# Two-layer fusion transformer, one core: finer steps of the stage ahead of the routing, score buffers and the norms of phi

### What is the reference?

```python
def _L0_tok_ref(x, W0, b0, W1, b1, W2, b2, Wf, bf, idx0, idx1, idx2):
    outs = [_level(x, idx, W, b, p, GP) for idx, W, b, p in Ws]      # gather pixels by idx, then t @ W.T + b
    n_tokens = outs[0].shape[1]
    outs = [outs[0]] + [_interp_linear(o, n_tokens) for o in outs[1:]]
    y = jnp.concatenate(outs, axis=-1)
    return y @ Wf.T + bf

def _L0_attn_ref(x, W_attn, b_attn):                                # 12 heads of 16
    qkv = x @ W_attn + b_attn
    ...
    scores = jnp.einsum('bhqd,bhkd->bhqk', q, k) * scale
    causal = jnp.tril(jnp.ones((T, T), dtype=bool))
    att = jnp.where(causal[None, None], jax.nn.relu(scores), jnp.zeros((), dtype=scores.dtype))
    out = jnp.einsum('bhqk,bhkd->bhqd', att, v)

def _L0_ffn_ref(x, phi, scale, w1, b1, w2, b2):                     # 32 experts, 32 slots each
    xn = _l2norm(x, axis=2)
    phin = scale * _l2norm(phi, axis=0)
    logits = jnp.einsum('bld,des->bles', xn, phin)
    d_w = jax.nn.softmax(logits, axis=-1)
    c_w = jax.nn.softmax(logits.reshape(b, l, E * S), axis=-1)
    slots = jnp.einsum('bld,bles->besd', xn, d_w)
    h = jax.nn.gelu(jnp.einsum('besd,edh->besh', slots, w1) + b1[:, None, :], approximate=False)
    eo = jnp.einsum('besh,ehd->besd', h, w2) + b2[:, None, :]
    return jnp.einsum('bkd,blk->bld', eo.reshape(b, E * S, d), c_w)

h = _L0_tok_ref(...)                                                # (4, 256, 192)
h = jnp.concatenate([h, txt], axis=1)                               # (4, 384, 192)
h = h + _L0_attn_ref(_layernorm(h), ...)
h = h + _L0_ffn_ref(_layernorm(h), ...)
h = h + _L1_attn_ref(_layernorm(h), ...)                            # decay-masked linear attention
h = h + _L1_ffn_ref(_layernorm(h), ...)                             # ternary-quantised weights
return h
```

### What does the change do?

The step list up to the routing is written anew. A product and its eviction are now separate entries (`blend` and `blend_out`, `mix` and `mix_out`, `pair` and `relu`, `floor` or `mask`, and so on), so each engine's order is set by itself. The text projections come ahead of the sums of phi; `qkv` is split into its three parts; `v` of the text and `logits` of tile 1 move earlier, as do the statistics of batches 1 to 3. There are six score buffers, four as before and two that become available when the buffers of the image preparation are read for the last time; each is given out by a plan. The key eviction of two groups goes to DVE, and off-diagonal scores go to ACT (`relu`) or DVE (`floor`). `fuse` gets a bank of its own, and its result is added by DVE with a second pass. The sums of squares of phi are taken as 128x8 (16 products of one column), root, reciprocal and Newton step work on 128x8, and the result is spread again: DVE writes diagonal blocks, two products with ones carry them to all partitions, ACT evicts them. Layer 1 has the same order as before.

```diff
+SLOTS0 = 4
...
     attention = [
-        ("gather", 2, 0, 2), ("gather", 1, 0, 4), ("stats0", 0), ("gather", 1, 4, 8), ("gather", 0, 0, 26),
-        ("split_wa",), ("rows", 2), ("norm0", 0), ("level", 2), ("phi_squares",), ("turn0", 0), ("turn0_h", 0),
-        ("turn0_l", 0), ("fold", 2), ("phi_sums",), ("qkv", 0), ("fold_out", 2), ("qkv_out", 0), ("v", 0),
-        ("rows", 1), ("phi_root",), ("level", 1), ("pair", 0, 2, 2), ("fold", 1), ("pair", 1, 2, 2),
-        ("phi_factor",), ("fold_out", 1), ("mix", 0, 2, 0), ("pair", 2, 2, 2), ("mix", 1, 2, 0),
-        ("join", 0, 2, 0), ("pair", 3, 2, 2), ("mix", 2, 2, 0), ("join", 1, 2, 0), ("blend", 0, 0),
-        ("blend", 1, 0), ("mix", 3, 2, 0), ("join", 2, 2, 0), ("fine", 0), ("own", 0), ("join", 3, 2, 0),
-        ("fuse", 0, 0), ("fuse", 1, 0), ("stats0", 1), ("gather", 0, 26, 32), ("norm0", 1), ("turn0", 1),
-        ("turn0_h", 1), ("turn0_l", 1), ("qkv", 1), ("qkv_out", 1), ("v", 1), ("pair", 0, 0, 0),
...
+        ("gather", 2, 0, 2), ("stats0", 0), ("gather", 1, 0, 3), ("rows", 2), ("rstd0", 0), ("split_wa",),
+        ("gather", 1, 3, 8), ("norm0", 0), ("rows_turn", 2), ("turn0", 0), ("rows_out", 2), ("level", 2),
+        ("turn0_h", 0), ("turn0_l", 0), ("gather", 0, 0, 25), ("phi_squares",), ("rows", 1), ("v", 0),
+        ("level_out", 2), ("qkv", 0, 1), ("v_out", 0), ("qkv", 0, 2), ("qkv_out", 0, 1), ("qkv", 0, 0),
+        ("keys_out", 0), ("rows_turn", 1), ("fold", 2), ("qkv_out", 0, 0), ("rows_out", 1), ("pair", 0, 2, 2),
+        ("fold_out", 2), ("level", 1), ("mask", 0, 2, 2), ("pair", 2, 2, 2), ("level_out", 1), ("fold", 1),
+        ("mask", 2, 2, 2), ("pair", 3, 2, 2), ("fold_out", 1), ("regroup", 0, 0), ("mask", 3, 2, 2), ("blend", 1, 0),
+        ("blend", 0, 1), ("blend", 1, 1), ("blend_out", 1, 0), ("mix", 3, 2, 0), ("blend_out", 1, 1),
+        ("blend_out", 0, 1), ("pair", 1, 2, 2), ("mix_out", 3, 2, 0), ("regroup", 0, 1), ("join", 3, 2, 0),
+        ("mask", 1, 2, 2), ("fine", 0), ("mix", 2, 2, 0), ("fine_out", 0), ("own", 0), ("mix_out", 2, 2, 0),
+        ("join_out", 3, 2, 0), ("join", 2, 2, 0), ("own_out", 0), ("blend", 0, 0), ("join_out", 2, 2, 0),
+        ("fuse", 1, 0), ("blend_out", 0, 0), ("fuse", 0, 0), ("fuse_out", 1, 0), ("phi_sums",), ("fuse_out", 0, 0),
+        ("stats0", 1), ("rstd0", 1), ("mix", 0, 2, 0), ("phi_floor",), ("phi_root",), ("mix", 1, 2, 0),
+        ("gather", 0, 25, 32), ("norm0", 1), ("mix_out", 1, 2, 0), ("phi_factor",), ("turn0", 1),
+        ("mix_out", 0, 2, 0), ("join", 0, 2, 0), ("turn0_h", 1), ("join", 1, 2, 0), ("join_out", 0, 2, 0),
+        ("phi_spread",), ("turn0_l", 1), ("regroup", 1, 0), ("qkv", 1, 2), ("join_out", 1, 2, 0), ("phi_norm",),
+        ("qkv", 1, 1), ("keys_out", 1), ("qkv", 1, 0), ("qkv_out", 1, 1), ("phi_scale",), ("v", 1), ("regroup", 1, 1),
+        ("qkv_out", 1, 0), ("fine", 1), ("v_out", 1), ("pair", 3, 0, 0), ("fine_out", 1), ("pair", 2, 0, 0),
+        ("phi_high",), ("mask", 3, 0, 0), ("own", 1), ("own_out", 1), ("mask", 2, 0, 0), ("phi_low",),
+        ("mix", 3, 0, 0), ("fuse", 0, 1), ("mix_out", 3, 0, 0), ("pair", 0, 0, 2), ("fuse_out", 0, 1), ("stats0", 2),
+        ("join", 3, 0, 0), ("relu", 0, 0, 2), ("fuse", 1, 1), ("pair", 3, 0, 2), ("join_out", 3, 0, 0), ("rstd0", 2),
+        ("fuse_out", 1, 1), ("pair", 1, 0, 0), ("relu", 3, 0, 2), ("norm0", 2), ("turn0", 2), ("mask", 1, 0, 0),
+        ("mix", 2, 0, 0), ("turn0_h", 2), ("mix_out", 2, 0, 0), ("pair", 0, 0, 0), ("turn0_l", 2), ("join", 2, 0, 0),
+        ("stats0", 3), ("qkv", 2, 2), ("mix", 1, 0, 0), ("qkv_out", 2, 2), ("join_out", 2, 0, 0), ("rstd0", 3),
...
             moe += [("slots_out", b - 1)]
-        if u < last:
+        if 0 < u < last:
             moe += [("logits", u + 1)]
         if turns:
             moe += turn(1, b + 1, 0)
@@ -114,30 +132,30 @@
         if turns:
             moe += [("turn", 1, b + 1, 1), ("turn_h", 1, b + 1, 1)]
...
-            if j[0] in fixed:
+            if j[0] in fixed and j[:2] not in (("logits", 0), ("logits", 1)):
                 bank = fixed[j[0]][j[-1]]
...
+def plan_scores(before):
+
+
+    at, free = {}, list(range(SLOTS0))
+    blends = sum(s[0] == "blend" for s in before)
+    for kind, *n in before:
+        if kind == "blend":
+            blends -= 1
+            if not blends:
+                free += [SLOTS0, SLOTS0 + 1]
+        if kind == "pair":
+            at[tuple(n)] = free.pop(0)
+        if kind == "mix":
+            b, qt, part = n
+            free = sorted(free + [at[b, kt, qt] for kt in PARTS[qt, part]])
+    return at
...
             def do_phi_root():
-                act.wait_ge(phi_ss, 2)
-                act.activation(rt, norm_sq, ACT.Sqrt).then_inc(phi_root, 1)
-
-            def do_phi_factor():
-                act.wait_ge(phi_inverse, 1)
-                act.activation(nt, rt, ACT.Square).then_inc(phi_square, 1)
+                await_drain(act, ("phi", 0))
+                act.activation(rt[:, :], ss[:, :], ACT.Sqrt).then_inc(phi_root, 1)
+
+            def do_phi_norm():
+                for v in range(2):
+                    job = ("phi", 1 + v)
+                    p = await_fill(act, job)
+                    drained(act.copy(phi_norm[:, 512 * v:512 * v + 512], p[:, :]), job)
...
+                drained(inst, ("qkv", g, m))
+
+            def do_relu(*n):
+
                 for i in range(HG):
-                    job = ("pair", b, kt, qt, i)
-                    p = await_fill(act, job)
-                    drained(act.activation(att[:, slot(b, kt, qt), i, :], p[:, 0:NG * P], ACT.Relu,
-                                           scale=float(HS) ** -0.5), job)
+                    p = await_fill(act, ("pair", *n, i))
+                    drained(act.activation(scores(*n)[:, i, :], p[:, 0:NG * P], ACT.Relu, scale=float(HS) ** -0.5),
+                            ("pair", *n, i))
 
             def do_mix(*n):
                 p = await_fill(act, ("mix", *n))
@@ -687,7 +735,7 @@
                     await_fill(act, ("join", *mixes[k - 3]))
                 drained(act.copy(oT[:, k % 3, :], p[:, 0:NG * P]), ("mix", *n))
...
-            def do_phi_sums():
-                for v in range(2):
-                    p = await_fill(dve, ("phi", v))
-                    drained(dve.tensor_scalar(norm_sq[:, 512 * v:512 * v + 512], p[:, :], L2_EPS * L2_EPS, None, ALU.max),
-                            ("phi", v))
-                for v in range(2):
-                    await_drain(dve, ("phi", v))
-                dve.nop().then_inc(phi_ss, 2)
-
-            def do_phi_root():
+            def do_phi_floor():
+                p = await_fill(dve, ("phi", 0))
+                drained(dve.tensor_scalar(ss[:, :], p[:, 0:KC], L2_EPS * L2_EPS, None, ALU.max), ("phi", 0))
+
+            def do_phi_factor():
+
+
                 dve.wait_ge(phi_root, 1)
-                dve.reciprocal(rt, rt).then_inc(phi_inverse, 1)
-
-            def do_phi_factor():
-
-
-                dve.wait_ge(phi_square, 1)
-                link(dve.tensor_tensor(nt, nt, norm_sq, ALU.mult))
-                settle()
-                link(dve.tensor_scalar(nt, nt, -0.5, 1.5, ALU.mult, ALU.add))
-                settle()
-                dve.scalar_tensor_tensor(out=norm_sq, in0=rt, scalar=scale_c, in1=nt, op0=ALU.mult, op1=ALU.mult
-                                         ).then_inc(phi_factor, 1)
+                link(dve.reciprocal(rt[:, :], rt[:, :]))
+                settle()
+                link(dve.tensor_tensor(nw[:, :], rt[:, :], rt[:, :], ALU.mult))
+                settle()
+                link(dve.tensor_tensor(nw[:, :], nw[:, :], ss[:, :], ALU.mult))
+                settle()
+                link(dve.tensor_scalar(nw[:, :], nw[:, :], -0.5, 1.5, ALU.mult, ALU.add))
+                settle()
+                link(dve.scalar_tensor_tensor(out=nw[:, :], in0=rt[:, :], scalar=scale_c, in1=nw[:, :], op0=ALU.mult,
+                                              op1=ALU.mult))
+                settle()
+                dve.wait_ge(square_in, 16)
+                dve.tensor_tensor(phi_diag, ident[:, :].unsqueeze(1).to_broadcast([P, KC, P]),
+                                  nw[:, :].unsqueeze(2).to_broadcast([P, KC, P]), ALU.mult).then_inc(phi_spread, 1)
 
...
-            def do_fuse(k, v):
+            def do_regroup(v, k):
+                some = (slice(0, EARLY), slice(EARLY, GP))[k]
+                dve.wait_ge(gathered[0][v][k], 16 * (some.stop - some.start))
+                dve.tensor_copy(r0[:, v, :, some, :].rearrange("p b j f -> p j b f"), g0[:, v, some, :, :]
+                                ).then_inc(regrouped[0], 1)
+
+            def do_blend_out(k, v):
                 p = await_fill(dve, ("y", k, v))
                 drained(dve.tensor_tensor(h[:, 2 * k:2 * k + 2, v, :], p[:, 0:2 * D].rearrange("p (b d) -> p b d", b=2),
                                           bias_row[:, 1, :].unsqueeze(1).to_broadcast([P, 2, D]), ALU.add), ("y", k, v))
+
```

(134 more changed lines are left out.)

143 lines of the change are left out of this document (69 added, 74 removed).

### Where does the old version spend its time?

The page is one execution under the profiler, slowest core; times in us unless marked ns, Lnnn a source line. Parts: engine busy times, 40 slices in busy tenths (PEclk is TensorE's granted clock), DMA queues, the critical chain, the costliest instruction groups (busy, mean ns, idle before and its releaser), DMA issues.

```text
span 504.9 us, 9586 instructions
## 1 busy us (share of the span) xinstructions
PE 435.2 (86%) x3632; PEld 361.9 (72%) x3632; DVE 277.9 (55%) x664; ACT 207.8 (41%) x475; POOL 151.9 (30%) x160
## 2 busy tenths in 40 slices
PE   0796857679896999998899999999998999984887
PEld 0454536367675555554799999999998999974887
DVE  3117732584635787875435433533335456789985
ACT  1325114148772364564443443444341133452341
POOL 6776022040404366767000000000000032245552
PEclk9996767979997999999999999999999999987989
DMA  7800000000400000006078877777740000000002
GB/s 195 226 5 6 2 0 4 1 3 3 190 3 1 0 1 1 0 1 249 14 279 316 285 280 257 262 267 274 266 177 1 1 0 2 1 1 0 1 30 66
DMA packets 13544, 46.34 MB, mean 92 GB/s; under 512 B 3952, under 2 KB 8224, under 8 KB 9408
## 3 DMA queue, kind: packets, MB, share of 16 engines
q1 hardware_dynamic: 12128, 45.19, 25.7%
q0 software_dynamic: 1376, 0.59, 0.9%
HBM read 44.59 MB, written 1.18 MB: 91 GB/s over the span
## 4 chain that ended last, share of the span: by engine, by line
PE 67%; DVE 14%; ACT 8%; issue 7%; DMA 2%; SPq 1%; DVEq 0%; POOL 0%; ACTq 0%
PE ps L1155 23%; PE ps L1433 14%; PE ps L1417 8%; PE ps L1423 5%; PE ps L1347 3%; PE ps L1384 3%; PE ps L1328 3%; ACT att L680 2%; DMA bias_col<-in_scale 2%; DVE att L981 2%; PE ps L1390 2%; DVE hid_h L1118 1%; DVE hid_l L1122 1%; PE ps L1401 1%; ACT q_h L743 1%
## 5 line engine op out<-in xcount | busy, mean ns | idle before, releaser
L1046 DVE TENSOR_TENSOR eok<-ps,eb_s 32x192 f32<-32x192 f32 (+1 forms) x128 | 45.3, 354 | 87.9 <-PE ps L1433 86.5
L725 ACT ACTIVATE hT<-ps,eb_s 128x128 f32<-128x128 f32 x192 | 52.9, 376 | 53.9 <-PE ps L1423 53.8
L1433 PE MATMUL ps<-ew,hT 128*128 128x192 f32 x384 | 70.7, 334 | 0.7 <-ACT hT L725 0.7
L1433 PEld LDWEIGHTS ps<-ew,hT 128*128 128x128 f32 x384 | 61.5, 190 | 4.6 <-ACT hT L725 0.9
L1417 PE MATMUL ps<-slotsT,ew 128*128 128x128 f32 x384 | 48.4, 276 | 1.8 <-DVE slotsT L1033 1.8
L1417 PEld LDWEIGHTS ps<-slotsT,ew 128*128 128x128 f32 x384 | 46.8, 192 | 2.1 <-issue 2.0
L510 POOL DMA_INDIRECT g<-in_x,idx_s x42 | 40.4, 963 | 14.0 <-issue 12.0
L577 POOL MEMSET q_l<- 64x768 f32 x1 | 0.7, 733 | 145.4 <-DVE eok L1046 145.4
L1155 PE MATMUL ps<-eok,cwT 128*128 128x192 f32 x192 | 32.4, 327 | 1.7 <-DVE eok L1046 1.7
L543 POOL TENSOR_TENSOR dw<-ex,sm 128x512 f32<-128x512 f32 x24 | 24.7, 1048 | 28.2 <-DVE sm L1020 28.2
L1328 PE MATMUL ps<-q_s,k_s 32*128 32x128 f32 x576 | 25.2, 312 | 8.9 <-DVE att L981 3.0
(11 more groups left out here) (204 smaller groups left out, 926.9 us busy)
## 6 DMA issues: line engine op xcount, KB each, us to landing
ew<-in_ew SPq DMA_DIRECT2D x32, 1152.0 KB, 5.1
phi_s<-in_phi SPq DMA_DIRECT2D x1, 1024.0 KB, 6.9
out_tokens<-y_out SPq DMA_DIRECT2D x3, 288.0 KB, 2.3
eb_s<-in_eb SPq DMA_DIRECT2D x4, 192.0 KB, 7.7
fw_s<-in_fw SPq DMA_DIRECT2D x1, 768.0 KB, 8.9
g<-in_x,idx_s POOLq DMA_INDIRECT x42, 2.3
wa_s<-in_wa SPq DMA_DIRECT2D x1, 576.0 KB, 4.1
wq_s<-in_wq SPq DMA_DIRECT2D x1, 576.0 KB, 6.4
```

The lines of the kernel that those rows point to most:

```text
L725: inst = act.activation(hT[:, j % 2, P * m:P * m + P], ps[2 * (j % 2) + m // 3][:, P * (m % 3):P * (m % 3) + P], ACT.Gelu, bias=eb1_s[:, b ...
L1046: inst = dve.tensor_tensor(eok[NS * j:NS * j + NS, bass.ds(it, 1), b, :].rearrange("p k d -> p (k d)"), ps[4 + j % 2][NS * b:NS * b + NS, ...
L1433: mm = pe.matmul(ps[4 + e % 2][:, 0:D], hT[:, e % 2, P * m:P * m + P], ew2_s[e % RING][:, m, :], start=(m == 0), stop=(m == NC - 1))
```

### How long did it take before?

| | |
|---|---|
| median of 3 runs | 506.49 us (506.43 to 513.02) |
| profiled execution | 506.75 us, span 504.9 us |
| PE busy | 435.2 us (86%) |
| PEld (weight load) busy | 361.9 us (72%) |
| DVE busy | 277.9 us (55%) |
| ACT busy | 207.8 us (41%) |
| POOL (GpSimd) busy | 151.9 us (30%) |
| chain that ended last | PE 67%, DVE 14%, ACT 8%, issue 7%, DMA 2% |

### Faster or slower?

The edit saved 7.6% of the run time.

The changed kernel took 468.44 us (median of 4, 467.31 to 472.75) against 506.46 us; the ratio is 0.9239, 95% interval 0.9142 to 0.9336. The prediction was 491 us with a range from 480 to 502: the right direction, and less than half of the gain.

The account below looks back on a forecast made before the run. Up to the routing the kernel was taken to be bound by PE's order. Gains of 10.5 + 4 + 2 = 16.5 us, less about 1 us for added DVE work, gave 491 us, range 480 to 502.

Parts of the forecast that it names:

- The place: Room for gain lies ahead of the routing, between 40 and 110 us; behind 160 us the change has nothing to give.
- The idle term: Between 40 and 110 us PE is idle for 21 us; half of it was expected to close, 10.5 us.
- The clock term: In three slow stretches between 40 and 110 us, 11.5 us are at stake at the low clock; perhaps 4 come back.
- The term for phi: Ahead of the text projections, phi sums cost PE 8.2 us; new sums and spread take about 6, saving 2 us.
- The 1 us set against the gain for added work on DVE: DVE's diagonal columns, second pass for `fuse` and some score and key evictions: less about 1 us of gain.
- The path of the sums: The phi sums, 8.2 us of PE ahead of the text projections, stand on the path to the first scores.
- The rival: Early evictions on DVE or ACT stall everything behind; with the low clock, 509 us; no chance of its own given.

### Why was the prediction wrong in size?

The measured 38 us come from PE's idle time ahead of the routing and from the low clock that went with it. Up to the first expert product PE was idle for 51.7 us before and 23.9 us after, and busy for 191.0 and 178.4 us. The waits went because evictions are placed apart from products, because more score buffers allow pairs to run ahead, and because DVE no longer carries a 6.55 us reciprocal. Each part was undone alone and compared with the change by the least run (467.3 us) and, in brackets, by the medians (468.4 us): evictions put back behind their products, 478.4 us, 11.1 lost (13.2); four score buffers in an order mended for them, 479.9 us, 12.6 lost (12.7); the old form of phi's norms, 473.1 us, 5.8 lost (11.6). Undone together they took 498.45 us at least and 506.32 us in the median, so 31.1 lost (37.9), close to the sums of 29.5 (37.4). What remained, PE's new order of products with the moved statistics and the new split of evictions between ACT and DVE, is worth 6 us by a single execution (498.45 against 504.64 us) and nothing by the other three.

- The place was right. The prediction put the room ahead of the routing, and nothing to gain behind. The first expert product came 40.4 us earlier, and the part behind it grew by 1 us.
- The idle term failed. The prediction counted 21 us of idle PE between 40 and 110 us and let half of it close, 10.5 us. Up to the first expert product 27.8 us closed. Both factors were too small. The attention goes on to 162 us, and these lines of the kernel before, which the prediction did not use, hold another 8.9 us of idle PE (busy 41.1 of 50 us):

```profile
110.00:120.00 10.00, 8.55 (x143) 7.47 (x145) 5.84 (x13) 5.26 (x14) 0.00 (x0) 1.00 0.01 3
120.00:130.00 10.00, 8.62 (x234) 7.12 (x234) 4.36 (x15) 9.57 (x21) 3.28 (x1) 1.00 0.01 2
130.00:140.00 10.00, 8.57 (x242) 7.16 (x234) 6.41 (x19) 6.54 (x16) 2.96 (x3) 1.00 0.61 239
140.00:160.00 20.00, 15.37 (x278) 12.29 (x278) 10.89 (x30) 11.36 (x24) 1.59 (x2) 0.87 0.01 3
```

  In the new order almost no idle time is left, 1.15 us in the 80 us behind 40 us. "Half" had no row under it. What could be read was that in the 70 us counted DVE was busy for 40.6 us and ACT for 20.4 us, so that neither engine stood against nearly all of PE's idle time going.
- What PE waited for was not read either. Of the 21 us, 8.7 us in three waits stood ahead of the transposes of normed tokens. What stood ahead of the second of them, in the kernel before (start and duration in us, in brackets the idle time before and what ended it):

```profile
99.91 1.95 DVE L981 SCALAR_TENSOR_TENSOR att<-ps,causal 128x384 f32<-128x384 f32 x4 [0.89 <-PE ps L1328]
...
101.77 0.66 DVE L900 TENSOR_SCALAR xn<-h,mv,rstd 128x192 f32<-128x192 f32 x2
...
102.53 1.09 PE L1252 MATMUL ps<-ident,xn 128*128 128x128 f32 x4 [2.68 <-issue]
```

  PE had no other product placed there while DVE masked four scores and then normed the tokens. The longest, 4.93 us, was the whole chain from the eviction of `h` over statistics, `rstd` on POOL and the norm. In the kernel after PE does not wait for normed tokens between 40 and 120 us.
- The clock term failed in the same way. The prediction gave 4 us of 11.5 us at stake. PE's busy time up to the experts fell by 12.6 us, although the norms add 0.9 us. The granted clock was 0.50 of full speed, the 1.2 GHz level, between 70 and 80 us before, where PE was busy for 4.1 of 10 us. As idle time went, it stayed at 1.00 from 60 to 120 us. The Trainium skill, page "TensorE: Matmul & The Clock Gate" (What's actually happening), says that activity releases a throttle that is on by default. The trace agrees with these two stretches, but not everywhere: with the old norms in the new order the clock stood at 0.50 from 40 to 60 us while PE was recorded as busy for 20.00 of 20 us, behind 5 us in which it had been busy for 2.7. So in this kernel the clock's part goes largely with the idle term and is no fixed fraction beside it; what brings the clock back at once or late stays open.
- The term for phi failed in its cause. The prediction saved 2 us because it priced the 16 short products and the spread at about 6 us of PE against 8.2 us for the wide sums. They took 9.0 us (7.1 and 1.9) against 8.1. Each record of one column still had its own load of a weight tile of 128 columns: in the kernel after the loads of the sums kept PEld busy for 6.8 of the 7.1 us. With all of it at the low clock the one-column sums took 8.3 us, and mostly at full clock 5.9 us (evictions put back); no run has the wide sums at full clock. What the norms bring, 5 us alone on the kernel before (ratio 0.9895) and 6 us or more within the change, can't come from PE, which pays more for them. It comes from the shorter work between sums and result, above all on DVE: with the old norms in the new order PE waited 9.96 us for an eviction that stood behind the reciprocal and the Newton step. The 1 us set against the gain for added work on DVE did not show: DVE's busy time up to the experts fell from 138.2 to 135.5 us.
- The path of the sums changed with the order. The prediction called the sums ahead of the text projections a cost on the path. In the kernel before the chain that ended last does run through them, here with the ten products behind them:

```profile
22.65 12.59 PE ps L1155 x18
```

  In the new order the gathers set this stretch: with only the sums put back ahead of the text projections the kernel's least run was 468.8 us, 1.5 us above the change and within its spread. What moving them is worth in the order of before wasn't run.
- The rival, that an eviction placed early stops all behind it, has its mechanism shown in the kernel with the old norms, but the new order avoids it: PE's waits from 12 us to the first expert product sum to 13 us instead of 40.

Still open: what six buffers are worth against the best order for four (12.6 us is an upper bound for this kernel); PE's old order with free evictions; and, each by itself, the keys on DVE, the new split of score evictions, the bank of `fuse` and the earlier statistics, none of which was undone.

### What carries over to other kernels?

Where one engine is the bottleneck and still idles in an order that couples each product with its eviction, read what each wait stands for and how busy the evicting engines are in that stretch: here they had room, nearly all of the bottleneck's idle time went, and most of the clock's loss with it, so price both together. A new order of products may be worth little until the evictions, the buffers and the one long instruction on the evicting engine give way too. Changing the shape of a product to one column saved nothing on balance here, where the weight loads were what it cost; a 128x1024 reciprocal turned into a 128x8 one saved more, as its engine evicts for others.

### What did the runs show of the hardware that was not expected?

- A one-column product isn't cheap. 32 records of 1 column, each with a weight tile of 128x128 or 64x128, took 348 ns in the median in the kernel after and kept PE busy for 7.1 us, partly at the low clock. All at the low clock, in the kernel before with only the new norms, they took 8.3 us, as much as 8 records of 512 columns at 1140 ns (8.1 us), which are pipelined behind fewer weight loads (8 instead of 32).
- A product of 512 f32 columns took 1057 to 1221 ns at 22 to 30 us of the kernel before, and 592 ns at 57 us of the kernel after. The column of the granted clock reads 1.00 in the first stretch. PE's text projections go from 0.63 us a record to 0.40 at 35 us, under the same 1.00; so early in this kernel the durations tell more than that column.
- The granted clock can stand low while PE is recorded as busy throughout: 0.50 from 40 to 60 us of the kernel with the old norms in the new order, where PE was busy for 20.00 of 20 us.
- The wide reciprocal took 6.55 us for 128x1024 on DVE, against 1.2 us for a product of two tiles of the same size; on 128x8 both take 0.17 to 0.18 us.
